# A layered decoder kernel: the dense-expert stages reordered, with the hidden activations kept in PSUM

## The edit

In the expert stages `h` is written into the PSUM bank that held the spread share, instead of SBUF. The subtraction for `hl` (`rest`) and that for the low output weights (`rest_of_down`), one after the other before, are taken apart. TensorE's gate passes are finished ahead of the up passes, its bank waits are made finer, and the shares are turned ahead of the first routed chunk. The ungated stage makes all its hidden chunks before it waits for the routing. GpSimd's subtractions start only when the normalised tokens are written, and the router weights are split after that. The router, which the second layer's low-rank stage also uses, picks the best experts with `max` and `match_replace` in place of an all-pairs comparison; some of its tiles move to PSUM. The row-selecting operand is widened to 128 rows.

```diff
+        if before_low is not None:
+            before_low(dve)
...
+    R, KEPT = E + ones, E + 8 - top
+
+    BLANK, TAKEN = -2e38, -3e38
     logits_bank, turn_bank = core.bank[7][:, 0:N], core.bank[7][:, N:2 * N]
-    R = E + ones
-    score, chosen_by, rank, total = carve(B, E), carve(B, E), carve(B, E), carve(B)
-    share = carve(B, R)
-    share_parts, shareT = exact_carve(B, 2 * R), exact_carve(N)
-
-    ahead = carve(B * E * (E + 1))
+    of_psum = lambda at, n: core.bank[7][:, at:at + B * n].rearrange("p (b n) -> p b n", b=B)
+    score, left, kept, share, sums = of_psum(32, E), of_psum(64, KEPT), of_psum(112, E), of_psum(144, R), core.bank[7][:, 178:178 + B]
+    listed, best, total = carve(B, KEPT), carve(B, 8), carve(B)
...
+        for b in range(B):
+            last = nc.vector.max(best[:, b, :], listed[:, b, 0:E])
         step(last)
-        step(nc.vector.tensor_reduce(rank, ahead.rearrange("p (b r) -> p b r", b=B)[:, :, 0:E * E].rearrange(
-            "p b (e f) -> p b e f", f=E), AX, ALU.add))
+        step(nc.vector.memset(best[:, :, top:8], BLANK))
+        for b in range(B):
+            last = nc.vector.match_replace(left[:, b, :], best[:, b, :], listed[:, b, :], TAKEN)
+        step(last)
...
+    DEEP = 2 if gated else 4
+    assert shared or chunks <= DEEP
...
-    first, partly, h = (carve(2, N) for _ in range(3))
+    select = exact(exact_carve(routed * P))
+    first, partly = carve(DEEP, N), carve(2, N)
...
+    h = c_bank
...
+    n_vector, n_gpsimd, n_tensor, n_scalar = normalise(core, s, before_low=gate_split.split)
+
+    def first_read(eng, i):
+
+        if not gated or i < shared:
+            eng.wait_ge(h_done, i + 1)
+        else:
+            eng.wait_ge(partly_done, i - shared + 1)
...
+        pool.wait_ge(s["xn_done"], B)
         for i, c in enumerate(order):
...
-        def hidden(i, c):
-            if i >= 2:
-                pe.wait_ge(h_done, i - 1)
+        def hidden(i):
             high = exact(wh[:, i % SLOTS, 0:IN]).rearrange("p (j m) -> p j m", m=P)
             low = exact(wl[:, i % LOW_SLOTS, 0:IN]).rearrange("p (j m) -> p j m", m=P)
+            banks = (g_bank[i % DEEP], u_bank[i % 2])
+
+            def high_passes(n):
+                if n == 0 and i >= DEEP:
+                    pe.wait_ge(first_done, i - DEEP + 1)
+                if n == 1 and i >= 2:
+                    first_read(pe, i - 2)
+                for k in range(KD):
+                    nc.tensor.matmul(banks[n], high[:, n * KD + k, :], xh[:, k, :], start=(k == 0), stop=False)
+                    nc.tensor.matmul(banks[n], high[:, n * KD + k, :], xl[:, k, :], start=False, stop=False)
+
+            def low_passes(n):
+                pe.wait_ge(wl_done, i + 1)
+                for k in range(KD):
+                    last = nc.tensor.matmul(banks[n], low[:, n * KD + k, :], xh[:, k, :], start=False, stop=(k == KD - 1))
+                last.then_inc((g_made, u_made)[n], 1)
+
             pe.wait_ge(wh_done, i + 1)
-            for j in range(PARTS_IN):
-                bank = (g_bank, u_bank)[j // KD][i % 2]
-                nc.tensor.matmul(bank, high[:, j, :], xh[:, j % KD, :], start=(j % KD == 0), stop=False)
-                nc.tensor.matmul(bank, high[:, j, :], xl[:, j % KD, :], start=False, stop=False)
-            pe.wait_ge(wl_in_done, i + 1)
-            for j in range(PARTS_IN):
-                bank = (g_bank, u_bank)[j // KD][i % 2]
-                last = nc.tensor.matmul(bank, low[:, j, :], xh[:, j % KD, :], start=False, stop=(j % KD == KD - 1))
-                if j % KD == KD - 1:
-                    last.then_inc((g_made, u_made)[j // KD], 1)
-            if c < routed:
-                if c == 0:
-                    share_tensor(pe)
-                    pe.wait_ge(shareT_done, 1)
-                    pe.wait_ge(select_done, 1)
-
-                nc.tensor.matmul(c_bank[i % 2], select[:, c * P:(c + 1) * P], exact(shareT[0:2 * E, :]),
-                                 start=True, stop=True).then_inc(c_made, 1)
+            high_passes(0)
+            if i > 0:
+                low_passes(0)
+            if gated:
+                high_passes(1)
+            if i == 0:
+                low_passes(0)
+            if gated:
+                low_passes(1)
+
+        def choose(i):
+            c = order[i]
+            if c == 0:
+                pe.wait_ge(shareT_done, 1)
+                pe.wait_ge(select_done, 1)
+            if i >= 2:
+                pe.wait_ge(hl_done, i - 1)
+
+            nc.tensor.matmul(c_bank[i % 2], select[:, c * P:(c + 1) * P], exact(shareT[:, :]),
...
+        if shared:
+            for step in range(chunks + LAG):
+                if step == shared:
+                    share_tensor(pe)
+                if step < chunks:
+                    hidden(step)
+                    if step >= shared:
+                        choose(step)
+                if step >= LAG:
+                    down(step - LAG)
+        else:
+            for i in range(chunks):
+                hidden(i)
+            share_tensor(pe)
+            for step in range(chunks + 1):
+                if step < chunks:
+                    choose(step)
+                if step >= 1:
+                    down(step - 1)
...
+        def take_first(i):
+            act.wait_ge(g_made, i + 1)
+            if i >= DEEP:
+                first_read(act, i - DEEP)
+            nc.scalar.activation(first[:, i % DEEP, :], g_bank[i % DEEP], ACT.Silu if gated else ACT.Copy).then_inc(first_done, 1)
+
+        def round_h(i):
+            act.wait_ge(h_done, i + 1)
+            if i >= 2:
+                act.wait_ge(down_made, i - 1)
+            nc.scalar.activation(exact(hh[:, i % 2, :]), h[i % 2], ACT.Copy).then_inc(hh_done, 1)
...
+        if shared:
+            for step in range(chunks + 1):
+                if step >= 1:
+                    round_h(step - 1)
+                if step == shared:
+                    share_scalar(act)
+                if step < chunks:
+                    take_first(step)
+                if step + 2 < chunks:
+                    split(step + 2)
+        else:
+            for i in range(chunks):
                 if i >= 2:
-                    act.wait_ge(down_made, i - 1)
-                nc.scalar.activation(exact(hh[:, i % 2, :]), h[:, i % 2, :], ACT.Copy).then_inc(hh_done, 1)
+                    split(i)
+                take_first(i)
+            share_scalar(act)
+            for i in range(chunks):
+                round_h(i)
...
-        gate_split.split(dve)
         n_vector(dve)
 
-        def hidden(i, c):
-
-            dve.wait_ge(first_done, i + 1)
+        def hidden(i):
+            c = order[i]
             if i >= 2:
                 dve.wait_ge(hl_done, i - 1)
-            source = first
+            dve.wait_ge(first_done, i + 1)
             if gated:
                 dve.wait_ge(u_made, i + 1)
-                out = partly if c < routed else h
-                last = nc.vector.tensor_tensor(out[:, i % 2, :], u_bank[i % 2], first[:, i % 2, :], ALU.mult)
-                source = partly
-            if c < routed:
-                dve.wait_ge(c_made, c + 1)
-                if gated:
-                    last.then_inc(partly_done, 1)
-                    dve.wait_ge(partly_done, c + 1)
-                last = nc.vector.tensor_tensor(h[:, i % 2, :], c_bank[i % 2], source[:, i % 2, :], ALU.mult)
-            last.then_inc(h_done, 1)
-
-        def rests(i):
+            if c >= routed:
+                nc.vector.tensor_tensor(h[i % 2], u_bank[i % 2], first[:, i % 2, :], ALU.mult).then_inc(h_done, 1)
+                return
+            source = first[:, i % DEEP, :]
+            if gated:
+                source = partly[:, i % 2, :]
+                nc.vector.tensor_tensor(source, u_bank[i % 2], first[:, i % 2, :], ALU.mult).then_inc(partly_done, 1)
+                dve.wait_ge(partly_done, c + 1)
+            dve.wait_ge(c_made, c + 1)
+            nc.vector.tensor_tensor(h[i % 2], c_bank[i % 2], source, ALU.mult).then_inc(h_done, 1)
+
+        def rest(i):
+
+            dve.wait_ge(hh_done, i + 1)
+            if i >= 2:
+                dve.wait_ge(down_made, i - 1)
+            nc.vector.tensor_tensor(exact(hl[:, i % 2, :]), h[i % 2], hh[:, i % 2, :], ALU.subtract).then_inc(hl_done, 1)
+
+        def rest_of_down(i):
 
             dve.wait_ge(wh_done, i + 1)
             if i >= LOW_SLOTS:
                 dve.wait_ge(down_made, i - LOW_SLOTS + 1)
             nc.vector.tensor_tensor(exact(wl[:, i % LOW_SLOTS, IN:W]), chunk_w[:, order[i], IN:W], wh[:, i % SLOTS, IN:W],
                                     ALU.subtract).then_inc(wl_down_done, 1)
-            dve.wait_ge(hh_done, i + 1)
-            nc.vector.tensor_tensor(exact(hl[:, i % 2, :]), h[:, i % 2, :], hh[:, i % 2, :], ALU.subtract).then_inc(hl_done, 1)
 
         routing = r_vector(dve)
-        for i, c in enumerate(order):
+        if not shared:
```

(69 more changed lines are left out.)

24 lines of the change are left out of this document (11 added, 13 removed).

## What the kernel has to compute

```python
scores = jax.nn.sigmoid(xf @ gate_w.T)
topk_w, topk_idx = jax.lax.top_k(scores, TOP_K)
topk_w = topk_w / (topk_w.sum(axis=-1, keepdims=True) + 1e-20)
topk_w = topk_w * SCALE
shared_out = jax.nn.silu(xf @ shared_wg.T) * (xf @ shared_wu.T) @ shared_wd.T
h = jax.nn.silu(jnp.einsum('td,efd->etf', xf, exp_wg)) * jnp.einsum('td,efd->etf', xf, exp_wu)
all_out = jnp.einsum('etf,edf->etd', h, exp_wd)
picked = all_out[topk_idx, jnp.arange(T)[:, None]]
routed_out = (topk_w[..., None] * picked).sum(axis=1)
return (shared_out + routed_out).reshape(B, S, D)
```

## The kernel as it stood

| | |
|---|---|
| time, median of 3 runs | 689.71 us (689.59 to 691.44) |
| profiled execution, span of the slowest core | 687.5 us |
| spans of the 8 cores | 669.6 to 687.5 us |
| PE, DVE, ACT, POOL busy | 86%, 65%, 48%, 35% |
| stretch of the last expert stage, 614 to 684 us | PE busy 64.46 us, DVE 59.44, ACT 31.04, POOL 27.84; granted clock 0.95 |
| stretch around the first expert stage, 160 to 215 us | PE busy 45.07 us, DVE 40.55, ACT 25.17, POOL 19.62; granted clock 0.94 |

### Profiler output for the unedited kernel

One profiled execution on the slowest core, in us unless ns is written; L12 is line 12 of the kernel. 1 busy time (PEld: TensorE's weight loads), 2 busy tenths in 40 slices (PEclk: granted clock), 3 DMA queues, 4 the chain that ended last, 5 costly groups with the idle time before them and its releaser, 6 DMA issues. The chain is left out here.

```text
span 687.5 us, 10636 instructions; the slowest of 8 cores (669.6 to 687.5 us)
## 1 busy us (share of the span) xinstructions
PE 592.1 (86%) x3716; PEld 479.3 (70%) x3716; DVE 444.6 (65%) x1088; ACT 327.4 (48%) x729; POOL 242.8 (35%) x238
## 2 busy tenths in 40 slices
PE   4999968986897899899899988896888778779997
PEld 4999935544886899855578877753565556578886
DVE  2777677994796476758645243269886244667996
ACT  5877628984543655334455542103244122354552
POOL 2655440111442445045846432123333011044442
PEclk8999988998999899978788876879799958869999
DMA  8950056004704700060000047030000293200000
GB/s 272 321 180 1 1 170 214 1 2 153 223 1 144 232 1 1 1 215 1 1 1 0 1 160 248 0 104 0 1 1 0 77 350 151 85 0 1 1 2 15
DMA packets 4068, 57.33 MB, mean 83 GB/s; under 512 B 560, under 2 KB 816, under 8 KB 1840
## 3 DMA queue, kind: packets, MB, share of 16 engines
q1 hardware_dynamic: 4016, 56.66, 25.1%
HBM read 56.40 MB, written 0.26 MB: 82 GB/s over the span
## 5 line engine op out<-in xcount | busy, mean ns | idle before, releaser
L1029 POOL TENSOR_TENSOR exact_parts<-arena,exact_parts 128x512 fp32r<-128x512 f32 (+1 forms) x43 | 54.4, 1265 | 75.8 <-PE bank L1074 52.3
L217 POOL TENSOR_TENSOR arena<-arena 128x1 f32<-128x1 f32 x24 | 12.8, 551 | 102.7 <-DVE arena L201 102.7
L1152 DVE TENSOR_TENSOR exact_parts<-arena,exact_parts 128x256 fp32r<-128x256 f32 x43 | 48.1, 1120 | 0.1
L1046 PE MATMUL bank<-exact_parts 128*128 128x256 f32 x164 | 45.6, 306 | 0.0
L1047 PE MATMUL bank<-exact_parts 128*128 128x256 f32 x164 | 44.7, 301 | 0.0
L178 PE MATMUL bank<-const_sb 128*128 128x128 f32 x176 | 29.8, 339 | 12.9 <-PEq L2713 5.3
L1108 ACT ACTIVATE arena<-bank 128x256 f32<-128x256 f32 x43 | 16.5, 383 | 51.0 <-PE bank L1051 50.8
L1092 ACT ACTIVATE exact_parts<-arena 128x768 fp32r<-128x768 f32 (+1 forms) x43 | 35.1, 817 | 11.0 <-DVE x_tokens L846 5.7
L178 PEld LDWEIGHTS bank<-const_sb 128*128 128x128 f32 x176 | 27.7, 248 | 16.8 <-DMA const_sb<-in_const 4.4
L1071 PE MATMUL bank<-exact_parts 128*128 128x256 f32 x86 | 28.4, 330 | 9.6 <-DVE exact_parts L1152 6.4
L1046 PEld LDWEIGHTS bank<-exact_parts 128*128 128x128 f32 x164 | 34.5, 210 | 0.5 <-issue 0.4
(11 more groups left out here) (376 smaller groups left out, 1910.9 us busy)
## 6 DMA issues: line engine op xcount, KB each, us to landing
arena<-in_w_L3f SPq DMA_DIRECT2D x1, 9616.0 KB, 33.5
arena<-in_w_L0a SPq DMA_DIRECT2D x7, 1280.0 KB, 22.4
arena<-in_w_L2a SPq DMA_DIRECT2D x1, 6800.0 KB, 23.7
arena<-in_w_L1a SPq DMA_DIRECT2D x1, 6280.0 KB, 24.4
arena<-in_w_L1x SPq DMA_DIRECT2D x1, 6272.0 KB, 23.0
arena<-in_w_L0f SPq DMA_DIRECT2D x1, 6088.0 KB, 23.3
arena<-in_w_L1f SPq DMA_DIRECT2D x1, 3608.0 KB, 13.9
arena<-in_w_L3sel SPq DMA_DIRECT2D x1, 1408.0 KB, 6.0
```

The source lines that it names most:

```text
L1029: nc.gpsimd.tensor_tensor(exact(wl[:, i % LOW_SLOTS, 0:IN]), chunk_w[:, c, 0:IN], wh[:, i % SLOTS, 0:IN], ALU.subtract).then_inc(wl_in_don ...
L1046: nc.tensor.matmul(bank, high[:, j, :], xh[:, j % KD, :], start=(j % KD == 0), stop=False)
L1152: nc.vector.tensor_tensor(exact(hl[:, i % 2, :]), h[:, i % 2, :], hh[:, i % 2, :], ALU.subtract).then_inc(hl_done, 1)
```

## Forecast, written ahead of the run

The prediction took VectorE to bound the long expert stages; gains of 12, 4 and 2 to 3 us, less 1 to 2 us, summed to about 17 us, giving 672.5 us, between 664 and 683 us.

## On the chip

The kernel now needs 3.5% less time.

The changed kernel takes 666.81 us (median of 4 runs, 661.69 to 669.74), the kernel before, run beside it, 689.65 us (median of 4): a ratio of 0.9653, with a 95% interval of 0.9594 to 0.9713. The profiled execution spans 667.9 us on its slowest core, after 687.5 us.

What follows compares the result with a forecast made beforehand.

Steps and rivals of the forecast that it cites:

- VectorE sets the pace, because the low pass of h waits for GpSimd: Long expert stages: VectorE, not TensorE, bounds the 2.82 us chunk; its low pass of h takes 1.52 us behind GpSimd's subtraction.
- h in PSUM is what takes that wait away, and so brings the gain: Expert stages: with h in PSUM its low pass should cost 0.42 us and no longer wait for GpSimd.
- TensorE needs only 19 x 0.12 = 2.28 us a chunk: Long expert stages: 19 matmuls at 0.12 us need 2.28 us, so the stage should reach about 2.35 us a chunk.
- The pass for the low output weights will now meet GpSimd, and that is harmless: Expert chunks: this SBUF pass meets GpSimd but is needed two chunks later; about 1.5 us of VectorE work behind it doesn't.
- 12 us in the last stage, 4 us in the first: Gain from shorter chunks: 25 chunks x 0.47 us in the last expert stage, 14 x 0.3 us in the first.
- The shorter router and the ungated stage's new order recover 2 to 3 us: Most of TensorE's 2.5 us wait for shares, plus a little in the low-rank stage, may be recovered: 2 to 3 us.
- The router weights' split and GpSimd's later start cost 1 to 2 us: The split, now between the norm and its low part, and GpSimd's later start lose 1 to 2 us.

## Review

### Why the prediction was right in the time and wrong in the cause

The prediction said 672.5 us, between 664 and 683; 666.8 us was measured, 0.9653 of before (0.9594 to 0.9713).

**The main cause.** The gated stages' chunk period fell from 2.81 to 2.28 us, because the change lifted two bounds that lay close together. One was the 2.81 us, in which VectorE's low pass of `h` (the subtraction that makes `hl`) waited for GpSimd; the new order, the rearranged programs of the engines, lifted it. TensorE's own was 2.65 us, not 2.28: the matmul that spreads the routing share used only 32 of 128 rows, and it broke the pace of the full ones around it, 0.37 us a chunk. Padding it to 128 rows removed that. With this padding alone undone in the changed kernel the period was 2.65 us again, the last stage 73.8 us for 65.9 and the first 47.9 for 44.3, and the kernel stood at 0.980 of before (0.972 to 0.988). With the padding alone in the old kernel the period stayed 2.81 us (0.992 of before), and with padding and h in PSUM in the old order it was 2.75 us (0.990). The old router is not what held that old order back: put back alone in the changed kernel, with the padding kept, it left the period at 2.28 us (0.969 of before). So neither part suffices: the new order without the padding stops at 2.65 us, the padding without the new order at 2.75 to 2.81 us. The Trainium skill's page "TensorEngine Tiling (Array Packing)", section "Tiling Modes", states that changing the tiling mode drains TensorE, a 32-row mode among them; the starts around the short matmul, 0.21, 0.31 and 0.22 us apart for 0.12, agree with that, though no run here shows the drain itself.

**How the 2.81 us came about.** The trace of before shows a circle of waits through three engines. GpSimd's subtraction for the gate and up weights runs from 642.75 to 644.08; the low pass of h, started 0.09 us behind it, ends at 644.36; the output product, which needs that pass, starts at 644.46; and GpSimd's next subtraction, which waits for an output product, starts at 645.56, 2.81 us after the last. The last matmul of one output product, behind which the subtraction of 642.75 starts, and the first of the next:

```profile
642.31 0.28 PE L1074 MATMUL bank<-exact_parts 128*128 128x256 f32 x1
...
644.46 0.36 PE L1071 MATMUL bank<-exact_parts 128*128 128x256 f32 x1
```

In the changed kernel ScalarE rounds a chunk's h, and VectorE makes its low pass, in the same round in which h is made: the pass that ends at 640.76 is needed by the output product at 643.38, so it has 2.6 us to spare where it had 0.1. That is read from the two traces; no run separates it.

**Step by step.**
- *VectorE sets the pace, because the low pass of h waits for GpSimd.* Right for the kernel before as to the wait: 1.52 us a pass, 0.42 once h was in PSUM. But VectorE was one link of the circle above, not the whole of it. The Trainium skill's page "SBUF — State Buffer", section "Who interferes with whom", has VectorE passes with two SBUF inputs contend with GpSimd's reads, one blocking the other wholly; the traces agree on who is held up, VectorE with 1.52 us for 0.42 where GpSimd started first, and GpSimd with 1.52 us for 1.33 where VectorE did.
- *h in PSUM is what takes that wait away, and so brings the gain.* Wrong as the cause. It does take the wait away, but with h in PSUM alone in the old kernel the period fell only to 2.65 us and the last stage to 80.3 us from 84.8. And it isn't needed: with h back in SBUF and all else as changed the period stayed 2.28 us and the kernel at 0.966. The new order, with the padding, suffices: VectorE still meets GpSimd once a chunk there (1.24 us), but in the pass for the low output weights, and the meeting fits into TensorE's period.
- *TensorE needs only 19 x 0.12 = 2.28 us a chunk.* This is the step that failed. It took the pace of full matmuls for all 19; with the short one among them TensorE needs 2.65 us. The loss was hidden before by the longer round. That the 2.28 us came true is luck: the change also padded that matmul, which the prediction did not price.
- *The pass for the low output weights will now meet GpSimd, and that is harmless.* Right: it started 0.05 us ahead of GpSimd in the slowest core and took 0.41 us; in other kernels of the new order it took 1.24 us at the same period.
- *12 us in the last stage, 4 us in the first.* The last stage's period gave 11 us, as priced. The first stage's 0.3 us a chunk was too small: most of its chunks took 2.81 us before too, so about 0.5 us each was won, and the stage gained 8.1 us in all. The last stage gained 18.9 us, since its start gave 7.1 us more. Of these the new router is 2.6 us (with the old one put back alone, padding kept, the start took 16.8 us for 14.2); the rest was not taken apart. The old router's passes were held up by GpSimd, TensorE paused 2.86 us, and for some 6 us behind that its granted clock was 0.50 to 0.59.
- *The shorter router and the ungated stage's new order recover 2 to 3 us.* The router's part came, in the gated stages above all, and the low-rank stage went from 40.2 to 38.7 us. The ungated stage went the other way, from 24.4 to 26.9 us. With the overlapped order put back the stage took 20.9 us and the kernel 0.9595 of before (0.951 to 0.968).
- *The router weights' split and GpSimd's later start cost 1 to 2 us.* About right, as far as the start of a stage shows it: the first low pass over the normalised tokens came 4.67 us after the norm's first pass for 4.36 in some cores, and 3.95 for 3.50 in others, so 0.3 to 0.45 us in each of the three expert stages.

So 17 us were expected and 22.8 came, by terms that were off both ways: the gated stages gave more than was priced, and the ungated one took some back.

Which piece of the new order opens the circle was not isolated. Finishing the gate first is not it (2.28 us without). What is left is the low pass of h ahead of the next chunk's products, ScalarE's rounding of h ahead of its next SiLU, or the finer bank waits; none was tried by itself.

### What to carry to other kernels

Measure an engine's pace over a whole round of its loop, from start to start, and look for the one instruction of another shape: a matmul that used 32 rows cost 0.49 us of the round among full ones of 0.12, and padding it with zeros made it one of them. Where two engines' rounds lie close (2.81 and 2.65 us here), lifting one bound shows only the other, so an experiment with one part alone undersells it. Where an engine is never idle but one of its passes is stretched by a wait, ask what that pass waits for and who waits for the pass: here the two met in a circle of 2.81 us. Keep short, dependent chains overlapped even in a stage of four chunks: the stage in which TensorE paused 1.33 us and more between its output products took 26.9 us, and 20.9 us with them overlapped; its granted clock was 0.50 to 0.70 on the eight cores, and 0.64 to 0.84 overlapped.

### What the runs showed of the hardware that was not expected

- One 32-row matmul among 128-row ones: steps of 0.21, 0.31 and 0.22 us around it where 0.12 is the rule, 0.37 us lost in all; in the last stage the period was 2.65 us in all three kernels in which TensorE with such a matmul was the bound. A 16-row one, in the first stage of the old kernel with h in PSUM, had the same steps.
- VectorE's pass with both inputs in SBUF and GpSimd's subtraction hold each other off in the order in which they start: with VectorE 0.05 us ahead they took 0.41 and 1.52 us, with GpSimd 0.09 us ahead 1.52 and 1.33 us, with GpSimd 0.35 us ahead 1.24 and 1.31 us. Held up, VectorE's pass ended 0.28 us behind GpSimd's. A VectorE pass with one input in PSUM took 0.42 us beside the same subtraction.
- The same kernel took 677.1 us (median) on one chip and 690.6 us on two others, with mean granted clocks about 0.92 and 0.89.
